# Value sums in two bursts per four tiles, row minima by a 99-column operand, combining product in the bank of the value sums

**Profile.** The page is one execution under the profiler, slowest core; times in us unless marked ns, Lnnn a source line. Parts: engine busy times, 40 slices in busy tenths (PEclk is TensorE's granted clock), DMA queues, the critical chain, the costliest instruction groups (busy, mean ns, idle before and its releaser), DMA issues.

```text
span 509.6 us, 15096 instructions; the slowest of 8 cores (500.2 to 509.6 us)
## 1 busy us (share of the span) xinstructions
PE 425.7 (84%) x5454; PEld 324.2 (64%) x5454; DVE 331.2 (65%) x755; ACT 309.0 (61%) x740; POOL 271.1 (53%) x426
## 2 busy tenths in 40 slices
PE   0999956763999799999799999989899899799385
PEld 0567943341677587777677877868687677566263
DVE  7995865662767757667646676676767767656171
ACT  1475733452677676767647776777666778668251
POOL 6100037885447566665627664566656555997310
PEclk9998979667899999999979999999999999989676
DMA  8498963375485877677758777777673657668612
GB/s 212 176 254 281 229 190 93 127 244 169 123 228 157 210 212 216 206 208 218 218 168 224 224 201 242 219 207 239 185 250 103 205 166 202 185 106 81 108 44 84
DMA packets 105966, 94.46 MB, mean 185 GB/s; under 512 B 7528, under 2 KB 92659, under 8 KB 105757
## 3 DMA queue, kind: packets, MB, share of 16 engines
q1 hardware_dynamic: 103110, 88.04, 60.2%
q0 software_dynamic: 1536, 3.15, 5.1%
q10 hardware_dynamic: 1248, 2.31, 1.3%
HBM read 51.20 MB, written 43.32 MB: 185 GB/s over the span
## 4 chain that ended last, share of the span: by engine, by line
PE 52%; issue 11%; DVE 10%; POOL 9%; DMA 6%; ACT 5%; SPq 4%; DVEq 3%; ACTq 0%; POOLq 0%
PE po L708 9%; PE lg L661 7%; PE pk L753 6%; PE tpy L685 5%; PE pk L763 5%; PE tpx L671 5%; PE aux L731 3%; POOL ein L1193 3%; DVEq L1505 3%; POOL bandu L1157 2%; POOL spread L1235 2%; PE tpy L671 2%; DVE tlin L1245 2%; PE lg L781 2%; PE aux L628 2%
## 5 line engine op out<-in xcount | busy, mean ns | idle before, releaser
L1157 POOL TENSOR_TENSOR bandu<-fold,consts 128x256 f32<-128x256 f32 x128 | 94.8, 754 | 47.9 <-DVE nmax L1527 47.0
L1527 DVE CUSTOM_DVE_ANT_0 lg<-lg,bandu,least 128x512 f32<-128x512 f32 x128 | 97.1, 759 | 29.3 <-DVE least L1514 15.0
L1084 ACT ACTIVATE probT<-tpx 128x512 f32<-128x512 f32 x128 | 77.2, 603 | 57.2 <-PE tpx L671 50.0
L1245 DVE SCALAR_TENSOR_TENSOR tlin<-consts,aux 128x128 f32<-128x128 f32 x113 | 39.2, 351 | 99.7 <-PE aux L628 93.6
L1514 DVE TENSOR_REDUCE least<-lg 128x1 f32<-128x512 f32 x128 | 87.6, 685 | 16.5 <-PE lg L661 16.2
L1100 ACT ACTIVATE prob<-lg,nmax 128x256 f32<-128x256 f32 x128 | 62.8, 491 | 48.1 <-DVE nmax L1527 41.0
L708 PE MATMUL po<-probT,vals 128*18 128x128 f32 x2048 | 78.0, 282 | 5.9 <-ACT out L1091 3.5
L708 PEld LDWEIGHTS po<-probT,vals 128*18 128x18 f32 x2048 | 49.2, 99 | 21.1 <-issue 9.9
L661 PE MATMUL lg<-keys,qa_even 96*128 96x128 bf16 (+7 forms) x232 | 51.7, 305 | 12.0 <-DVE least L1514 6.6
L1094 ACT ACTIVATE probT<-tpy 128x256 f32<-128x256 f32 x128 | 49.5, 387 | 17.9 <-PE tpy L671 11.5
L685 PE MATMUL tpy<-consts,prob 128*128 128x128 f32 x256 | 56.8, 305 | 0.4 <-ACT probT L1095 0.4
(11 more groups left out here) (221 smaller groups left out, 813.6 us busy)
## 6 DMA issues: line engine op xcount, KB each, us to landing
skew<-tlin SPq DMA_DIRECT2D x32, 512.0 KB, 4.8
prow<-prob SPq DMA_DIRECT2D x96, 128.0 KB
fq<-skew SPq DMA_DIRECT2D x16, 512.0 KB, 5.5
near<-prow SPq DMA_DIRECT2D x64, 128.0 KB
wi<-in_wi SPq DMA_DIRECT2D x16, 512.0 KB, 6.3
xn<-in_wo SPq DMA_DIRECT2D x16, 512.0 KB, 6.1
keys_x<-opnd_x SPq DMA_DIRECT2D x12, 288.0 KB, 6.5
keys<-opnd_k SPq DMA_DIRECT2D x24, 136.0 KB, 4.7
```

The costliest lines, as they stand in the source:

```text
L1084: a.activation(places(NT // 2, NT), tpx[:], ACT.Exp, scale=-1.0).then_inc(tpx_read, 1)
L1157: p.tensor_tensor(bandu[:, n % NF, 0:WIN].rearrange("p (a c) -> p a c", a=2), fold[:, hd, t].rearrange("p (a c) -> p a c", a=1).to_broadca ...
L1527: v.tensor_tensor_reduce(yb, yb, bandu[:, n % NF], 1.0, found, ALU.add, ALU.min, accum_out=nmax[:, n % NM:n % NM + 1]).then_inc(max_ready, 1)
```

**Timings so far.**

| what | value |
|---|---|
| median of 3 runs | 508.66 us (507.58 to 512.05) |
| profiled execution: its own time | 511.39 us |
| profiled execution: span of the slowest core | 509.6 us |
| PE busy | 425.7 us (84%) |
| PEld busy | 324.2 us (64%) |
| DVE busy | 331.2 us (65%) |
| ACT busy | 309.0 us (61%) |
| POOL busy | 271.1 us (53%) |
| granted clock of the slowest core | 0.927 |
| 150 to 450 us: PE at L671 idle behind DVE `acc` L1506 | 6.9 us in 22 waits |
| 150 to 450 us: PE at L628 idle behind ACT's queue | 5.6 us in 12 waits |
| 150 to 450 us: PE at L708 idle behind ACT `out` L1091 | 0.6 us in 2 waits |
| DVE `hid` L1549, one | 0.69 us |
| ACT `probT` L1084, `nearT` L918, `out` L1091, one each | 0.60, 0.59, 0.27 us |

**Computes.**

```python
# x: (8, 1024, 256), 16 heads of hd = 16, distances clipped to -64..64
xn = layernorm(x)
q, k, v = heads(xn @ Wq), heads(xn @ Wk), heads(xn @ Wv)
rel = clip(r[:, None] - r[None, :], -64, 64) + 64
a_q, a_k, a_v = Eq[rel], Ek[rel], Ev[rel]
logits = (q @ k.T + einsum('bhld,lmd->bhlm', q, a_k) + einsum('bhmd,lmd->bhlm', k, a_q)
          + einsum('lmd,lmd->lm', a_q, a_k)) / sqrt(hd)
attn = softmax(logits)
out = attn @ v + einsum('bhlm,lmd->bhld', attn, a_v)
# experts: 8 of 256 -> 1024 -> 256, the best 2 for each token, capacity 128
y = x + out + moe(xn)
```

**Modification.** Of the value sums of a four, sets 0 to 4 are issued in the first of its four steps and sets 5 to 7 with the two near sets in the third; the second and fourth step have none. The far scores come ahead of the value sums in every step. The combining product writes columns 128 to 195 of `po` instead of `tpx`; the value sums of the next four, not the far scores, wait until VectorE has normed them. It comes one step earlier, and the loop has one step fewer. The product that turns the minima into rows takes an operand of 99 columns, of which the last three are the minima of the tile and the others zeros or the minima of other tiles; ScalarE reads the same three rows as before.

```diff
--- before.py
+++ after.py
@@ -60,7 +60,7 @@
 NF = 3
 NSK = 4
 LW, LT, LP = 2, 6, 11
-LROWS, LNEAR, LOUT = 4, 10, 16
+LROWS, LNEAR, LOUT = 4, 10, 15
 END = STEPS + LOUT - 2
 QL_FIRST = 3
 QL_PER_CHUNK = 3
@@ -70,6 +70,8 @@
 NCH = P // RQ_C
 QL_PARKED = 5
 XW = P * (NT + 1)
+
+BURSTS = ((0, 1, 2, 3, 4), (), (5, 6, 7, "near", "nearA"), ())
 AHEAD = 2
 V_PAIRS = 4
 PAIRS = GH // 2
@@ -287,7 +289,8 @@
         tabv = sb("tabv", [P, 2, VW])
         nmax, mfull, mrest = sb("nmax", [P, NM]), sb("mfull", [P, QD]), sb("mrest", [P, QD])
         least = sb("least", [P, 2])
-        mparts = sb("mparts", [P, 2, QD, 3], BF16)
+
+        mparts = sb("mparts", [P, 2, ROW_M + QD * PARTS], BF16)
         rz = sb("rz", [P, QD])
         drow, dprod, scol, cols_s = sb("drow", [P, 2, HD]), sb("dprod", [P, 2, HD]), sb("scol", [P, 2]), sb("cols_s", [P, 4])
         gate, chosen, where = (sb(n, [P, TOPK, NT]) for n in ("gate", "chosen", "where"))
@@ -674,7 +677,6 @@
                 def far_probs(k):
                     pe.wait_ge(rows_ready, k // QD + 1)
                     ge(pe, tpx_read, k)
-                    ge(pe, normed, (k + LT - LOUT) // QD + 1 if k + LT >= LOUT else 0)
                     far(k, tpx, NT // 2, NT, 0).then_inc(tpx_done, 1)
 
                 def near_probs(k):
@@ -689,13 +691,13 @@
                     q, at = divmod(k, QD)
                     hd = q // 2
                     if at == 0:
-                        ge(pe, out_ready, q)
+                        ge(pe, normed, q)
                         pe.wait_ge(tpx_read, QD * (q + 1))
                         pe.wait_ge(tpy_read, QD * (q + 1))
-                    if at == QD - 1:
+                    if "near" in BURSTS[at]:
                         pe.wait_ge(near_read, q + 1)
                         pe.wait_ge(nearA_ready, q + 1)
-                    for what in ((0, 1, 2), (3, 4, 5), (6, 7), ("near", "nearA"))[at]:
+                    for what in BURSTS[at]:
                         for c in range(QD):
                             tile = QD * q + c
                             t = tile % NT
@@ -706,10 +708,10 @@
                             else:
                                 table, probs = vals[:, hd, value_tile(t, what), :], probT[:, tile % NP, place(t, what), :]
                             last = t_.matmul(po[CG * c:CG * c + VW, 0:P], table, probs, start=what == 0, stop=what == "nearA")
-                    if at == 2:
-                        last.then_inc(pvt_done, 1)
-                    if at == QD - 1:
-                        last.then_inc(pv_done, 1)
+                        if what == NT - 1:
+                            last.then_inc(pvt_done, 1)
+                        if what == "nearA":
+                            last.then_inc(pv_done, 1)
 
                 def rows(n):
 
@@ -719,7 +721,7 @@
                         pe.wait_ge(ql_ready, ql_reads(n - 1))
                         pe.wait_ge(parts_ready, q + 1)
                         for c in range(QD):
-                            last = t_.matmul(aux[ROW_M:ROW_U, c * P:(c + 1) * P], mparts[:, q % 2, c, :], identb[:], start=True, stop=True)
+                            last = t_.matmul(aux[0:ROW_U, c * P:(c + 1) * P], mparts[:, q % 2, PARTS * c:PARTS * c + ROW_U], identb[:], start=True, stop=True)
                         last.then_inc(rows_done, 1)
                     q = quad_at(n, LNEAR)
                     if q is not None:
@@ -871,10 +873,10 @@
                     if n == LP:
                         pe.wait_ge(po_cleared, 1)
 
-                    work = (values, n - LP), (far_probs, n - LT)
-                    for does, k in work if quad_at(n, LOUT) is not None else work[::-1]:
-                        if 0 <= k < STEPS:
-                            does(k)
+                    if 0 <= n - LT < STEPS:
+                        far_probs(n - LT)
+                    if 0 <= n - LP < STEPS:
+                        values(n - LP)
                     rows(n)
                     if 0 <= n - LT < STEPS:
                         near_probs(n - LT)
@@ -894,9 +896,7 @@
                     if q is not None:
 
                         pe.wait_ge(out_ready, q + 1)
-                        ge(pe, tpx_read, min(n + 1 - LT, STEPS))
-                        ge(pe, normed, q)
-                        t_.matmul(tpx[:, 0:QD * OW], out[:, q % 2], combine[:], start=True, stop=True).then_inc(outT_done, 1)
+                        t_.matmul(po[:, P:P + QD * OW], out[:, q % 2], combine[:], start=True, stop=True).then_inc(outT_done, 1)
 
             @block.scalar
             def _(act):
@@ -1197,7 +1197,7 @@
                         q = n // QD
                         pool.wait_ge(max_ready, n + 1)
                         mine = nmax[:, QD * q % NM:QD * q % NM + QD]
-                        part = mparts[:, q % 2]
+                        part = mparts[:, q % 2, ROW_M:].rearrange("p (c k) -> p c k", k=PARTS)
 
                         p.tensor_scalar(mfull[:], mine, -1.0, None, ALU.mult).then_inc(part_ready, 1)
                         pool.wait_ge(part_ready, 4 * q + 1)
@@ -1336,6 +1336,7 @@
 
                 v.memset(keys_x[KR:K_LEFT, 0:H // 2].rearrange("k h n -> k (h n)").bitcast(F32), ONE_PAIR).then_inc(x_rows_set, 1)
                 v.memset(wd[:], 0.0)
+                v.memset(mparts[:, :, 0:ROW_M], 0.0)
                 for u in range(2):
                     v.memset(kx[u][:, 0:PAD, 0], 0.0)
                 spread_of(0)
@@ -1500,7 +1501,7 @@
 
                     hd, quad = divmod(q, 2)
                     dve.wait_ge(outT_done, q + 1)
-                    sums = tpx[:, 0:QD * OW].rearrange("p (t c) -> p t c", t=QD)
+                    sums = po[:, P:P + QD * OW].rearrange("p (t c) -> p t c", t=QD)
                     v.reciprocal(rz[:], sums[:, :, HD])
                     dve.drain()
                     v.tensor_tensor(acc[:, QD * quad:QD * (quad + 1), HD * hd:HD * (hd + 1)], sums[:, :, 0:HD],
```

**Outcome.** New time over old: 1.0297, so slower.

| | before | after |
|---|---|---|
| median | 509.99 us (10 runs, 507.58 to 514.22) | 525.62 us (10 runs, 523.50 to 527.81) |
| ratio to before | 1 | 1.0297 (1.0260 to 1.0334) |
| profiled execution: its own time, span | 511.39, 509.6 us | 525.39, 523.6 us |
| PE busy | 425.7 us | 421.5 us |
| DVE, ACT, POOL busy | 331.2, 309.0, 271.1 us | 333.2, 307.8, 269.8 us |

The change costs 15.6 us, while TensorE is busy for 4 us less (its weight loads, PEld, go from 324.2 to 337.8 us, beside the products). The products did not become more work; something became a wait.

What follows compares the result with a forecast made beforehand. The prediction took TensorE, running its loop in one order, to bound the kernel; 508.7 less 19 (bursts, operand), plus 12 (wait), plus 5 (other losses), less 1.5 (tail) was given as about 506, stated as 507 us, range 499 to 514.

Steps and rivals of the forecast that it cites:

- 508.7 - 19 + 12 + 5 - 1.5: Whole kernel: 508.7 us, less 19 on bursts, plus 12 longer wait, plus 5 other losses, less 1.5 shorter tail.
- 0.84 us for it: Value sums behind the far scores: new wait for the normed sums, norm at 1.15 us less far scores of 0.31 us.
- 0.47 to 0.54 us more in each four: Value sums waiting for the norm: time lost on the longer wait per four tiles, some 11 to 13 us over 32 fours.
- 0.60 us won in each four: TensorE's loop: 0.40 us from two fewer bursts and 0.2 us from the 99 columns; 19 us over 32 fours.
- 5 us for all else that would be lost: ScalarE's copy of the sums needed a step earlier, VectorE's expert product of 0.69 us ahead of some norms: 5 us, estimated.
- the far scores to shrink from 0.31 to 0.23 us: Products ahead of a burst: 0.31 us where the same 512 columns take 0.23 us, so 0.08 us per burst removed.
- the right dependence for the value sums: Value sums now wait for the normed sums, with only the far scores, 0.31 us, in front instead of a burst of 24.
- about 0.12 us behind a burst and 0.08 us ahead of it: Each burst of value sums: fixed cost beside its records, 0.20 us in all; two fewer per four tiles win 0.40 us.
- 0.2 us in each four: Row minima: 99 columns instead of three, with the products ahead of them, expected to take 0.2 us less.
- The rival that the prediction named: Emptied steps: ScalarE's chain (0.60 + 0.59 + 0.27 us) outlasts TensorE, combining product 0.4 us later per four, 515 us; no separate chance.

**Why the prediction was wrong.**

The forecast was 507 us, with a range of 499 to 514, and slower by over 1% had a chance of 0.20. The kernel before took 510.0 us in the ten runs, the changed one 525.6. The terms of the forecast as written (508.7 - 19 + 12 + 5 - 1.5) make 505.2 us and not 506; that slip is small beside the miss.

**The main cause.** In the changed kernel the value sums of the next four tiles wait until VectorE has normed the sums of the last four, and only two groups of scores (0.23 and 0.38 us) stand between the combining product and that wait. Between VectorE's minimum of the scores of tile 20 and that of tile 100, the steady stretch of 20 fours, TensorE idles 17.4 us for it (0.87 us each), before the change 6.0 us. TensorE runs everything of that stretch in one order, and the idle time was lost there. Shown by two kernels. With VectorE norming ahead of its 0.69 us minimum and nothing else changed, the wait fell to 6.2 us, the stretch from 261.3 to 246.6 us (before the change 247.8) and the time to 509.1 us (one execution), where the kernel before took 509.2 to 511.1 on the same chip. With the first burst one step later, behind the norm, the wait was zero and the time 499.2 us; when the norm was then moved a step later too, the wait was 16.9 us and the stretch 18.4 us longer again.

**The wait was sized rightly.** The prediction took 0.84 us for it, behind far scores of 0.31 us, by the chain that starts with the position product (TensorE's product into the bank `aux` in each step): its read, the minimum, the reciprocal and the norm on VectorE. The timeline of the changed kernel has 1.14 us from the far scores to the value sums in a plain four, against 1.15 forecast, of which the profile shows 0.76 us as idle. Where the expert product of VectorE comes first it is up to 1.4 us of idle time. The prediction expected 0.47 to 0.54 us more in each four than before, and the expert product on top; measured are (17.4 - 6.0) / 20 = 0.57 us, the expert product in it. The exchange of far scores and value sums alone, in the kernel before, cost 12 us, from 509.9 to 521.8.

**The step that failed is the other side of the sum.** The prediction set 0.60 us won in each four, 19 us in all, against that wait, and allowed 5 us for all else that would be lost. In the 20 fours (core 5) the value sums fell from 56.3 to 50.8 us, 0.27 us each, and 0.38 on core 4 (48.7 us), where the clock stayed up; the row minima (the product that turns the minima into rows) fell by 0.08 us and the scores by 0.10 us each. That is 0.46 us won where 0.60 was set. The larger miss is in what was lost. The prediction took the far scores to shrink from 0.31 to 0.23 us where no burst follows them; they grew, from 25.3 to 31.9 us in the stretch, 5.1 us of it in the two steps that the bursts had left and 1.6 us ahead of the wait for the norm. TensorE idled 4.0 us ahead of the near products, where it never had, and 2.3 us more at the position product. Together that is 13 us in 20 fours, where the allowance had 5 us for all 32. And the 0.60 us was counted in all 32 fours: in the 12 outside the stretch that is 7 us won, yet the kernel there is 2 us slower and not faster (15.6 less 13.5). What holds those fours no run took apart.

**Why it failed.** A step was treated as a sum of its products. The row minima and the near products share the bank `aux` with the position product, and the program lets them start only when VectorE has read it. What stood in front of them before, a burst or the wait for the norm, had covered that read. With that gone, TensorE reached them early and waited: in the steps looked at, the row minima started 0.43 us behind the far scores, against 0.31 us before, and the near products 0.65 us behind them. All 40 groups of both kinds in the stretch started 0.10 us after the end of VectorE's read. Work taken from a step is no time won when the next thing in that step depends on another engine whose chain starts with the step. The kernel with the norm ahead of the minimum shows the size: there the wait for the norm is as before, both savings are in place, and the time is still that of before. Two bursts alone, in the second and fourth step with the old operand, did the same: 509.9 against 509.9 us, with the wait for the norm gone and the value sums 7.5 us shorter in the stretch, while TensorE's other idle time there rose from 8.1 to 17.0 us. No run covered the near products alone, so the price of that one read stays an account from the timeline.

**The bank.** The prediction named the right dependence for the value sums, and the move of the combining product from the bank of the far scores to that of the value sums only changed who waits. The sums use columns 128 to 195 and the value sums 0 to 127, so it may seem that no wait is needed. The Trainium skill, PSUM — Partial Sum Buffer, section PSUM bank collisions raise a hardware error, says that two engines must not touch the same bank in the same 32 partitions at a time, even at different columns. No run here tried it without the wait.

**The cost of a burst beside its products.** The prediction took about 0.12 us behind a burst and 0.08 us ahead of it: 16 records took 0.56 us from start to start where 8 more cost 0.22 us, and the four far scores ahead 0.31 us. The changed kernel bears out the part behind: 40 records in 1.22 us, 5 x 0.22 + 0.12. For the operand of 99 columns the prediction had 0.2 us in each four, 6.4 us in its sum. With three columns in the changed kernel the time was 530.1 us where 99 gave 525.6, each beside its own kernel before; in the stretch that is 2.1 us or 0.10 in each four, and the rest is not tied to the operand by any row. The Trainium skill, TensorEngine Tiling (Array Packing), section Key Properties, states that a change of the tiling mode drains TensorE. The traces fit that, with 0.32 us for four products of three columns and 0.23 us for four of 99; that it is a drain which makes the difference is not shown by a run.

**The rival that the prediction named** was ScalarE's chain outlasting TensorE in the emptied steps, with the combining product 0.4 us late, and 515 us. The combining product waits at most 0.08 us on core 5 in the stretch. It waits 0.8 to 1.3 us for ScalarE in most fours behind tile 104, where the time did not grow (39.1 and 38.4 us from tile 112 to 127). The emptied steps did cost, but through VectorE's read of the bank and ScalarE's release of it, and the time went past that too.

**What to carry to other kernels.**

In an engine that runs in order, a block of products does two things: it takes time, and it covers the latency of whatever the next product waits for. Before moving a block, write down for each step what stands behind it and when the other engine releases that, and count the block as won only where nothing waits. Put the longest block between the request (here the combining product) and the wait for its answer: the same two bursts cost 3% in steps one and three and won 2% in steps two and three.

**What the runs showed of the hardware that was not expected.**

TensorE's granted clock fell in steps with several short waits. On core 7 of the changed kernel it idled for 0.36, 0.61, 0.77 and 1.07 us between 200.6 and 206.6 us, in steps without expert products, and then the granted clock fell (windows of that core: the stretch, its length, the busy time of PE, PEld, DVE, ACT and POOL; the last three columns are the clock, the share of the DMA engines, and GB/s):

```profile
203.00:206.00 3.00, 1.68 (x16) 1.02 (x13) 2.22 (x5) 2.66 (x9) 0.72 (x1) 1.00 0.51 135
206.00:208.00 2.00, 1.40 (x32) 1.27 (x36) 1.29 (x5) 0.54 (x1) 0.41 (x2) 0.69 1.01 331
208.00:210.00 2.00, 2.00 (x22) 1.42 (x15) 0.00 (x0) 0.29 (x2) 1.82 (x5) 0.50 0.91 324
```

The burst took 2.24 us instead of 1.29:

```profile
206.60 2.24 PE L710 MATMUL po<-probT,vals 128*18 128x128 f32 x40 [1.07 <-DVE acc L1507]
```

0.50 is the lower of the two levels, 1.2 GHz. In the same steps the clock fell on every core but core 4, between 206 and 212 us, and on six cores again near 340 us; core 4 had such waits there too (0.37, 0.62, 0.78 and 1.06 us) and kept 2.4 GHz. The stretch from tile 20 to 100 took 261.2 to 264.5 us on the six cores with two falls, 258.9 us on core 6 with one and 258.4 us on core 4 with none. So about 2.5 us of the 13.5 may be the clock, an estimate from the cores. That the waits brought it down is not shown: no kernel tested it, and the kernel with the far scores ahead of the value sums in every step, with a wait of 1.08 us in each four, kept a granted clock of 1.00 through the stretch on all eight cores.
